# First stage of a two-layer graph-attention kernel: logits from centred vectors in four column groups, roots on GpSimd, edges counted by signs

**Profiler page.** How to read it: one execution, slowest core, us unless ns; L and a number is a source line. 1 busy time by engine, 2 the same in 40 slices (tenths; PEclk the granted TensorE clock), 3 DMA queues, 4 the chain that set the end, 5 groups by cost and what they waited for, 6 DMA issues and landing times. The chain is left out here.

```text
span 4045.4 us, 67781 instructions
## 1 busy us (share of the span) xinstructions
PE 3608.9 (89%) x21977; PEld 2145.0 (53%) x21978; DVE 2481.3 (61%) x5637; ACT 1529.3 (38%) x2497; POOL 735.1 (18%) x1253
## 2 busy tenths in 40 slices
PE   5842389999999999999999999999999996489898
PEld 3320146655655655565565566556556654266665
DVE  8974765654555565455556546555654635699998
ACT  2321153443343344344334434433443433244444
POOL 0047120100000000000001000000000000267666
PEclk9975799999999999999999999999999998699999
DMA  7530011112111111211111121111112100378887
GB/s 227 149 93 4 15 50 42 52 39 56 36 43 45 41 51 36 59 36 42 46 42 49 37 59 36 43 46 40 48 40 59 37 24 14 91 229 235 233 236 215
DMA packets 146115, 300.82 MB, mean 74 GB/s; under 512 B 83695, under 2 KB 83774, under 8 KB 141710
## 3 DMA queue, kind: packets, MB, share of 16 engines
q1 hardware_dynamic: 117531, 205.18, 17.4%
q0 software_dynamic: 27168, 92.72, 8.7%
q10 hardware_dynamic: 1175, 0.07, 0.0%
HBM read 260.43 MB, written 93.94 MB: 88 GB/s over the span
## 5 line engine op out<-in xcount | busy, mean ns | idle before, releaser
L1596 PE MATMUL lay_pm<-w,lay_gh 128*128 128x512 f16 x2560 | 903.4, 378 | 0.0
L1572 PE MATMUL lay_pm<-lay_zh,w1h 128*128 128x500 f16 x1920 | 717.7, 374 | 24.4 <-DVE lay_h L1424 10.6
L1574 PE MATMUL lay_pm<-lay_zh,w1l 128*128 128x500 f16 x1920 | 718.0, 374 | 0.0
L1573 PE MATMUL lay_pm<-lay_zl,w1h 128*128 128x500 f16 x1920 | 717.9, 374 | 0.0
L1597 PE MATMUL lay_pm<-w,lay_gh 128*128 128x258 f16 x2560 | 699.7, 273 | 0.0
L1219 POOL DMA_INDIRECT lay_raw<-in_x_dram,lay_idx x190 | 200.4, 1055 | 2481.7 <-PE lay_pz L1537 1591.7
L1479 ACT ACTIVATE lay_ex<-lay_pm,b1c,scale 128x500 f32<-128x500 f32 x320 | 245.4, 767 | 829.2 <-PE lay_pm L1574 829.2
L1596 PE MATMUL lay_pm<-w,lay_gl 128*128 128x512 f16 x1280 | 483.9, 378 | 0.0
L1378 DVE TENSOR_SCALAR lay_ex<-lay_ex,scale 128x500 f32<-128x500 f32 x320 | 153.6, 480 | 488.6 <-ACT lay_ex L1479 486.2
L1470 ACT ACTIVATE lay_rows_hi<-lay_raw,lay_bias,lay_scale 128x768 f16<-128x768 f32 x190 | 194.8, 1025 | 633.6 <-DMA lay_raw<-in_x_dram,lay_idx 633.6
L1596 PEld LDWEIGHTS lay_pm<-w,lay_gh 128*128 128x128 f16 x2560 | 250.9, 98 | 281.3
(11 more groups left out here) (346 smaller groups left out, 5652.2 us busy)
## 6 DMA issues: line engine op xcount, KB each, us to landing
x<-in_x_dram SPq DMA_DIRECT2D x20, 1500.0 KB
out_x<-x SPq DMA_DIRECT2D x100, 288.0 KB
out_own<-h SPq DMA_DIRECT2D x100, 288.0 KB
out_dram<-out_x SPq DMA_DIRECT2D x100, 288.0 KB
lgt_x<-in_x_dram SPq DMA_DIRECT2D x20, 1344.0 KB
h<-lay_h SPq DMA_DIRECT2D x80, 336.0 KB
w<-in_L_gnn_W_dram SPq DMA_DIRECT2D x6, 1024.0 KB, 8.9
sm_wraw<-in_L_gnn_W_dram SPq DMA_DIRECT2D x16, 384.0 KB
```

What stands on the lines that cost most here:

```text
L1572: pe.matmul(o, c.w1h[:, d, cols], zh[:, d, h], start=(d == 0), stop=False)
L1573: pe.matmul(o, c.w1h[:, d, cols], zl[:, d, h], start=False, stop=False)
L1574: ins = pe.matmul(o, c.w1l[:, d, cols], zh[:, d, h], start=False, stop=(d == DC - 1))
L1596: pe.matmul(oa[:], x[:, k, nodes], wt[:, k, 0:512], **go)
```

**Timings so far.**

| What | Value |
|---|---|
| Device time, median of 3 runs | 3989.52 us (3988.38 to 3990.61) |
| Span of the profiled execution, core 0 | 4045.4 us |
| Mean granted TensorE clock of that execution | 0.952 |
| TensorE busy, whole span | 3608.9 us (89%) |
| VectorE busy, whole span | 2481.3 us (61%) |
| Stretch 220 to 240 us: TensorE, VectorE, ScalarE busy | 19.50, 16.46, 13.58 us |
| Stretch 240 to 260 us: TensorE, VectorE, ScalarE busy | 7.45, 8.66, 5.32 us |

**Computes.**

```python
def _gat_layer(x, src, dst, W, a_src, a_dst, b, heads, d_out, concat):
    N = x.shape[0]
    h = (x @ W).reshape(N, heads, d_out)
    as_n = jnp.einsum('nhd,hd->nh', h, a_src)
    ad_n = jnp.einsum('nhd,hd->nh', h, a_dst)
    e = jax.nn.leaky_relu(as_n[src] + ad_n[dst], NEG_SLOPE)
    ...  # softmax over the edges of each dst, weighted sum of h[src], plus b
x = x + gnn(layernorm(x), edge_index, ...)   # two such layers: 4 heads of 512, elu, then 1 head of 768
x = x + ffn(layernorm(x)[None], ...)[0]      # 768 -> 96 -> 768 with gelu
```

**Modification.** The eight vectors are centred (their mean over the 768 entries subtracted) once, before the rounds, so that a block's product needs no correction by the row's mean. The product writes 32 columns into one of four column groups for each of six slices of the 768 values; the four groups' partial sums lie in 128 rows and are added while they are turned back, by a product with a 128 x 8 selection matrix in place of a transposition. The whole refinement of the root is done on GpSimd, in seven operations, and mean and root are written straight into the output table. The count of edges becomes 79 sign operations on ScalarE (128 x 200 each) and 79 products on TensorE that add them up: 49 before round 1 and three in each round after it. The largest weight is bounded by the root of the weights' summed squares, from six squares on ScalarE, and W1 is split in 12 pieces in rounds 8 to 19. The indices and the first block are loaded ahead of the weights. The core of the diff:

```diff
+DOTS = 32
+GROUPS = 128 // DOTS
...
-        v1, vsum = m.sb("v1", [128, DC, 2 * HEADS]), m.sb("vsum", [TN, 2 * HEADS])
+        v1, pick = m.sb("v1", [128, DC, DOTS]), m.sb("pick", [128, 2 * HEADS])
...
-        pl = [m.ps(f"pl{i}", [2 * HEADS, SN]) for i in range(2)]
-        pd = m.ps("pd", [TN, NT, 2 * HEADS])
-        pv = first.bank[0:TN, 0:2 * HEADS]
-        lines = m.sb("lines", [2 * HEADS, 2, SN])
...
+        pl = [m.ps(f"pl{i}", [128, SN]) for i in range(2)]
+        pd = shared[0:TN, 0:NT * 2 * HEADS].rearrange("p (t h) -> p t h", t=NT)
+        pv = shared[:, 64:64 + 2 * HEADS]
+        lines = m.sb("lines", [128, 2, SN])
...
+            first.sync(sp)
+            load(0, 0)
             for tile, src in ((asrc, "a1_src"), (adst, "a1_dst")):
                 sp.dma_start(tile, io[src].rearrange("(a h) d -> a (h d)", a=1).broadcast_to([128, DH])).then_inc(weights, 16)
             for k in range(DC):
                 sp.dma_start(w1[:, k], io["W1"][128 * k:128 * k + 128, :]).then_inc(w1_in[k], 16)
-            for b in range(NB):
+            for b in range(1, NB):
                 load(b, b)
-            first.sync(sp)
...
             def step(s, b, j):
-                if within(s + 1):
-                    rough_rstd(s + 1, (b + 1) % NB)
-
-            rough_rstd(0, 0)
+
+                q = Chain(pool, newton, 6 * s)
+                pool.wait_ge(var_ready, s + 1)
+                q.link(nc.gpsimd.tensor_tensor(ve[:], table[:, b, :, TW1 - 1], eps[:], ALU.add))
+                q.link(nc.gpsimd.tensor_tensor(rough[:], ve[:], power[:], ALU.pow))
+                q.link(nc.gpsimd.tensor_tensor(sq[:], rough[:], rough[:], ALU.mult))
+                q.link(nc.gpsimd.tensor_tensor(sq[:], sq[:], ve[:], ALU.mult))
+                q.link(nc.gpsimd.tensor_tensor(sq[:], sq[:], minus[:], ALU.mult))
+                q.link(nc.gpsimd.tensor_tensor(sq[:], sq[:], plus[:], ALU.add))
+                nc.gpsimd.tensor_tensor(table[:, b, :, TW1 - 1], rough[:], sq[:], ALU.mult).then_inc(rstd_ready, 1)
...
 
         @block.vector
         def _(dve):
-            PER = 2 * NT + NT + 3
+            PER = 2 * NT
 
             def statistics(u, b, j):
 
                 q = Chain(dve, chain, PER * u)
                 dve.wait_ge(xin[b], 32 * (j + 1))
+                if within(u, 1):
+                    dve.wait_ge(var_ready, u)
                 for t in range(NT):
                     for half in range(2):
                         q.put(nc.vector.bn_stats(stats[:, t, half], x[:, b, t, half * (D // 2):(half + 1) * (D // 2)]))
+                if within(u, NB):
...
                 for t in range(NT):
-                    q.put(nc.vector.bn_aggr(mv[:, b, t], stats[:, t].rearrange("p a b -> p (a b)")))
-                q.wait()
-                nc.vector.tensor_scalar(ve[:, b], mv[:, b, :, 1], EPS, None, ALU.add).then_inc(var_ready, 1)
-
-            def refine(u, b):
-
-                q = Chain(dve, chain, PER * u + 3 * NT)
-                dve.wait_ge(pow_ready, u + 1)
-                q.link(nc.vector.tensor_tensor(sq[:], rough[:, b], rough[:, b], ALU.mult))
-                q.link(nc.vector.tensor_tensor(sq[:], sq[:], ve[:, b], ALU.mult))
-                q.link(nc.vector.tensor_scalar(sq[:], sq[:], -0.5 * SX, 1.5 * SX, ALU.mult, ALU.add))
-                nc.vector.tensor_tensor(rstd[:, b], rough[:, b], sq[:], ALU.mult).then_inc(rstd_ready, 1)
-
-            def finish(s, b, j):
-
-                q = Chain(dve, table_chain, s)
+                    ins = nc.vector.bn_aggr(table[:, b, t, 2 * HEADS:TW1], stats[:, t].rearrange("p a b -> p (a b)"))
+                ins.then_inc(var_ready, 1)
+
+            def finish(s, b):
+
                 dve.wait_ge(rstd_ready, s + 1)
-                if within(s, 1):
-                    dve.wait_ge(table_ready, s)
-                if within(s, NB):
-                    dve.wait_ge(stored[b], 32 * j)
-                q.put(nc.vector.tensor_tensor(shift[:], mv[:, b, :, 0:1].broadcast_to([TN, NT, 2 * HEADS]),
-                                              vsum[:].rearrange("p (a h) -> p a h", a=1).broadcast_to([TN, NT, 2 * HEADS]),
-                                              ALU.mult))
-                nc.vector.tensor_copy(table[:, b, :, 2 * HEADS], mv[:, b, :, 0])
-                nc.vector.tensor_copy(table[:, b, :, 2 * HEADS + 1], rstd[:, b])
-                q.wait()
                 dve.wait_ge(turned_back, s + 1)
-                nc.vector.tensor_tensor(shift[:], pd[:], shift[:], ALU.subtract).then_inc(shifted, 1)
-                dve.wait_ge(shifted, s + 1)
-                nc.vector.scalar_tensor_tensor(out=table[:, b, :, 0:2 * HEADS], in0=shift[:], scalar=1.0 / SX,
-                                               in1=rstd[:, b].rearrange("p (t a) -> p t a", a=1).broadcast_to([TN, NT, 2 * HEADS]),
+                nc.vector.scalar_tensor_tensor(out=table[:, b, :, 0:2 * HEADS], in0=pd, scalar=1.0 / SX,
+                                               in1=table[:, b, :, TW1 - 1:TW1].broadcast_to([TN, NT, 2 * HEADS]),
                                                op0=ALU.mult, op1=ALU.mult).then_inc(table_ready, 1)
...
             def step(s, b, j):
                 if within(s + 1):
                     statistics(s + 1, (b + 1) % NB, j + (b + 1) // NB)
+                if s == 0:
+                    center()
                 if within(s - 2):
-                    finish(s - 2, (b - 2) % NB, j - (b < 2))
-                if within(s + 1):
-                    refine(s + 1, (b + 1) % NB)
+                    dve.wait_ge(turned_back, s - 1)
+                    first.scaling(dve, s)
+                    finish(s - 2, (b - 2) % NB)
                 first.beside(dve, s)
+
+            def center():
+
+                dve.wait_ge(vsum_done, 1)
+                nc.vector.scalar_tensor_tensor(
+                    out=v1[:, :, 0:2 * HEADS], in0=pv.rearrange("p (a h) -> p a h", a=1).broadcast_to([128, DC, 2 * HEADS]),
+                    scalar=-1.0 / D, in1=v1[:, :, 0:2 * HEADS], op0=ALU.mult, op1=ALU.add).then_inc(v_ready, 1)
...
             first.vector(dve)
             ch = Chain(dve, v_chain)
+            ch.put(nc.vector.memset(v1[:], 0.0))
+            pc = Chain(dve, picks)
+            pc.link(nc.vector.tensor_tensor(pick[:], c.ident[:, 0:2 * HEADS], c.ident[:, DOTS:DOTS + 2 * HEADS], ALU.add))
+            for g in range(2, GROUPS):
+                pc.link(nc.vector.tensor_tensor(pick[:], pick[:], c.ident[:, DOTS * g:DOTS * g + 2 * HEADS], ALU.add))
+            statistics(0, 0, 0)
             dve.wait_ge(weights, 32)
             for k in range(DC):
...
@@ -367,11 +366,16 @@
             def step(s, b, j):
                 for t in range(NT):
                     copy_turned(s, b, t)
-                    if t == 0 and within(s, 1):
+                    if t == 0:
                         copy_lines(s - 1, (b - 1) % NB)
+                    if t == 1:
+                        first.signs(act, s)
                 first.high(act, s)
 
-            rounds(act, step)
+            for t in range(NT):
+                copy_turned(0, 0, t)
+            first.begin(act, w1_in)
+            rounds(act, step, 1)
             copy_lines(NS - 1, NB - 1)
...
             def dots(s, b):
+
                 pe.wait_ge(xt_ready, NT * s + NT)
                 if within(s, 2):
                     pe.wait_ge(lines_ready, s - 1)
                 for k in range(DC):
-                    ins = pe.matmul(pl[b % 2][:], v1[:, k], xt[:, b % 2, k], start=(k == 0), stop=(k == DC - 1))
+                    g = k % GROUPS
+                    ins = pe.matmul(pl[b % 2][DOTS * g:DOTS * g + DOTS, :], v1[:, k], xt[:, b % 2, k],
+                                    start=(k < GROUPS), stop=(k + GROUPS >= DC))
                 ins.then_inc(dots_done, 1)
 
             def lines_there(s):
                 pe.wait_ge(lines_ready, s + 1)
                 if within(s, 1):
-                    pe.wait_ge(shifted, s)
+                    pe.wait_ge(table_ready, s)
 
             def turn_back(s, b):
+
                 for t in range(NT):
-                    ins = pe.transpose(pd[:, t], lines[:, b % 2, TN * t:TN * t + TN], c.ident[0:2 * HEADS, 0:2 * HEADS])
+                    ins = pe.matmul(pd[:, t], lines[:, b % 2, TN * t:TN * t + TN], pick[:], start=True, stop=True)
                 ins.then_inc(turned_back, 1)
 
             def step(s, b, j):
                 for t in range(NT):
-                    if t == 2 and within(s, 1):
+                    if t == 2:
                         lines_there(s - 1)
                     turn(s, b, t, j)
-                    if t == 0 and s == 1:
-                        vector_sums()
                     if t == 0:
+                        dots(s - 1, (b - 1) % NB)
+                    if t == 2:
                         first.tensor(pe, s)
-                    if t == 0 and within(s, 1):
-                        dots(s - 1, (b - 1) % NB)
```

(240 more changed lines are left out.)

39 lines of the change are left out of this document (13 added, 26 removed).

**Outcome.** Change in run time: +1.3%.

The changed kernel takes 4044.11 us (median of four runs, 4036.59 to 4049.99) against 3990.07 us before: a ratio of 1.013, 95% interval 1.0116 to 1.0144. Nearly all of it is lost in the first stage.

The account below looks back on a forecast made before the run. VectorE and TensorE were taken to bound the first stage's 9.9 us rounds; 7.5 us rounds save about 46 us over 19 rounds, less 8 us later start, about 38 us net: 3951 us, 8 times in 10 between 3932 and 3982.

Parts of the forecast that it names:

- What bounded the kernel before: First stage, steady 9.9 us per 500-node block: set by VectorE, busy 18.4 of 20 us, and TensorE, 17.7.
- The price of the dot products in column groups: TensorE, each block: 5.2 us falls to 2.9 us if only different groups overlap, 1.7 us with full overlap.
- The turning back and the counts: TensorE, each block: four transpositions kept, three small counting products and a two-pass turning back, together put at 1.5 us.
- I take 7.5 us a round: First-stage round of 7.5 us instead of 9.9: 2.4 us times 19 rounds saves about 46 us.
- the transfers: DMA in each first-stage round: a block of 1.54 MB needs about 6.2 us.
- The later start of the rounds: Round 1 some 8 us later: weights land behind indices and first block; weight-vector products, second block's statistics and centring precede it.
- The strongest way to a slower kernel: Column groups do not overlap: dots stay 5.2 us, round about 10.1 us, kernel about 4001 us; chance of slower 0.10.
- the sum by work: First-stage round by engine: VectorE 5 to 6 us, TensorE 6.5 to 8, ScalarE about 6, DMA about 6.2.

**Why the prediction was wrong.**

- The forecast was 3951 us, faster by some 38 us; measured were 4044.11 us, slower by 54. The main cause: the change lets VectorE write mean and variance straight into the output table, and so makes the statistics of a block wait for the store of the block four before it, which closes a loop through VectorE, TensorE, the sync engine and the memory in each round. With eight table slots in place of four and nothing else changed, the kernel took 3968.94 us; with four slots and the store issued ahead of the next load instead of behind it, 3975.4 us; with the same wait added to the kernel before and nothing else, that kernel went from about 3990 to 4037.26 us.
- What bounded the kernel before was read rightly: VectorE and TensorE both nearly full in a round of 9.9 us.
- The price of the dot products in column groups, forecast at 1.7 to 2.9 us a block instead of 5.2, was right: twelve passes took 1.87 us at the full clock (1.00 from 64 to 66 us), close to the 1.7 us of full overlap (four pass times of 0.42 us), so different groups do overlap. The Trainium skill says of separate tiles of the array that they can work in parallel (page "TensorEngine Tiling (Array Packing)", section "Tiling Modes"), and the trace agrees. The turning back and the counts, put at 1.5 us together, measured 0.94 for turning back and 0.42 for the counts.
- The step that failed is "I take 7.5 us a round". This time of a round was summed from each engine's work and the transfers, as if the engines ran freely beside each other; the waits that the diff adds were put at nothing. The work did allow a round of 6.13 us, which the changed kernel shows as long as its four table slots are unused. Then the rounds take 12.7 to 16.4 us. One of 14.64 us is made up of 0.34 us for aggregation and scaling, 4.7 us until TensorE has turned the last two tiles and the logits back and the load is issued, 0.9 us until the store is, and 8.7 us until the store's landing lets the next aggregation start.
- The same step passed over a second loop. W1 is split into high float16 pieces, which ScalarE makes at the end of a round, and low ones, which VectorE makes from them; VectorE now waits for a high piece in the round that makes it, where before a round lay between. This loop hides behind the first: with the high pieces made a round earlier and four slots the kernel still took 4036.23 us; with eight slots the same move took it from 3968.94 to 3929.24 us.
- The later start of the rounds, behind the weights, was put at 8 us: the first dot products start at 56.77 us instead of 44.58, so 12.2 us later.
- The strongest way to a slower kernel that was named, column groups that do not overlap, is not what happened.
- With both loops opened, by eight slots and the earlier high pieces, the kernel takes 3929.24 us, 65 us less than the kernel before beside it (3993.87 us): the sum by work was even too cautious. Its rounds are 6.6 to 6.9 us from 100 to 127 us, with the DMA engines full (share 1.02 and 0.99) and VectorE waiting for x, so the transfers, which the forecast put at 6.2 us, bound them, and not TensorE's work. It is the order of the waits that turned the gain into a loss, and the work of the change is not to blame. The lower clock (0.69 on average from 80 to 200 us, 0.96 before) follows from the waits: with both loops opened it is 0.93 in the same stretch, with the same work on TensorE for each block.

**What to carry to other kernels.**

When a change moves the first write of a buffer to an earlier point, count again how many slots the ring needs: a slot is taken from its first write to the landing of its store, not to its issue. After summing the work of each engine, follow each wait of the diff once round: if an engine waits in round s for what another makes at the end of round s, or for a store issued at the end of round s - 1, the round is the length of that loop and not the largest busy time. In a profile such a loop is seen where all engines are partly idle and none is full; then put the store ahead of the load, add slots, or make the product a round earlier. Begin with the longest loop: the shorter one opened alone gave 8 us here, and 40 us once the longer one was open.

**What was not expected of the hardware.**

- A store of 19.5 KB (125 rows, in two transfers) issued behind a load of 1.5 MB on the same queue let its waiter go 7.5 to 8.8 us after its issue. Put ahead of the load it stood behind the load of the round before only, was issued 5.4 us sooner after its table was ready, and the idle time that it caused fell from 80.7 to 17.5 us over the stage.
- Where TensorE had stood about 5 us for its partners, its six transpositions of the next tile took 1.48 us and not 0.83, at a granted clock of 0.50 (124.9 to 131.0 us). From the start of these to the issue of the load behind them 4.48 us passed; with the store put ahead of the load the same work took 2.57 and 2.97 us (74.94 to 77.51, 82.76 to 85.73) at a clock of 1.00. So the wait is paid a second time, with 1.5 to 1.9 us a round, in the loop that it lengthens.
- Twelve passes of float32 products in four column groups, six slices on four groups, took 1.87 us, where the twelve passes on the one tile before took 5.20 us, 2.8 times as long; one pass time (5.20 / 12 = 0.43 us) times the four that two groups have to do one after another is 1.7.
